# Moving a row-factor multiply from GpSimd to VectorE, four routing steps one sequence on, and factors stored in token order

## The chip, the cores and the metric

One core of one Trainium2 chip runs the whole program in one launch. The metric is device time in microseconds (us), the median of several runs; lower is better. Engines: TensorE (PE in the rows; PEld is its weight load), VectorE (DVE), ScalarE (ACT), GpSimd (POOL), SyncE (SP, which here only issues DMAs). Each has its own instruction queue, worked off in order; semaphores tie them together.

## The reference

64 sequences of 128 tokens and width 256, fp32. `x` gets cross attention with 16 heads on a layer-normed `x` and a context, then a mixture of 8 experts (two for each token), each with its residual.

```python
x = x + attn(_layernorm(x), ctx, ctx, Wq, bq, Wk, bk, Wv, bv, Wo, bo)
# attn: softmax(Q K^T / 4) V per head, 16 heads of 16, then @ Wo + bo
h = _layernorm(x)
probs = softmax(h @ kernel_router_DE)
weights, indices = top_k(probs, 2); norm = softmax(weights)
y_e = (silu(h @ gating[e]) * (h @ up[e])) @ down[e]
x = x + sum over the two experts of norm * y_e
```

The layer norms have no weights: `(x - mean) / sqrt(var + 1e-5)`.

## The kernel before

The program is written out engine by engine, each with its own instruction list and hand-set waits. It has two stages. In the **attention stage** (0 to about 535 us) 16 groups `g` of four sequences `b` = 0 to 3 are worked, `i = 4 g + b` being the sequence's number; the function `stage_a` of each engine lists what it does in each sequence. In the **expert stage** (from about 540 us) tiles of tokens sorted by expert go through gate, up and down products.

One sequence: TensorE computes `scores` of sequence i (operand `heads`: queries and keys that SyncE's `spread_keys` and `spread_queries` lay out by DMA one sequence ahead, L314). VectorE takes the row maxima from PSUM (`row_max`, L1121), TensorE transposes them (`swap_max`, L641), VectorE takes them off the queries (`q_less`, L1128), TensorE computes the scores transposed (L649), ScalarE takes exponentials (`probs`, L962). One sequence later TensorE multiplies with the values (L660) and VectorE divides by the sums (`attn`, L1142) and turns the result (`attnT`, L1149); two sequences later comes the output product and VectorE's residual (L1155). Behind `attnT`, at the end of each of its sequences, VectorE does small pieces of the routing of group g - 2 (`route_shift`, `route_first` at b = 0, `route_second`, `route_third` at b = 1, `route_fourth` at b = 2; each operation waits for the one before), and only then `row_max` of the next sequence.

Layer norm 1 is split. The means go into centred `wq`; the factors `rstd` (one for each token) scale `xT_sb`, a second copy of `x` that is loaded transposed (width on partitions, tokens along the free axis), into `xnT`, from which the queries of the next group are computed. The factors stand one for each partition, and must stand along the free axis and on every partition. So VectorE takes statistics of group g + 2 in sequence 3 (`first_stats`, `first_eps`); GpSimd takes the power -1/2 (`root`, L468) in the same sequence; SyncE stores `rstd` (128 partitions x 4) to a DRAM row `rstd_rows` at b = 0 of the next group (`store_rstd`, L324), issues the spreads for the next sequence, waits for the store's landing, loads the row back repeated on all partitions (`repeat_rstd`, L331, into the upper half of `xn`) and issues `load_xT` (L296). At b = 1 GpSimd multiplies (`scale_xT`, L488), which `queries(g + 1, 0)` of TensorE at b = 2 wait for.

```python
nc.gpsimd.tensor_tensor(xnT[:].rearrange("p c (b t) -> p c b t", t=TOK), xT_sb[:]...,
                        rstd_rep.rearrange("p (t b) -> p b t", b=GROUP).unsqueeze(1).broadcast_to([P, DC, GROUP, TOK]),
                        ALU.mult).then_inc(s_scaled, 1)
```

GpSimd's list at b = 1: some `write_rows` (indirect DMAs of finished rows), `root2` (L472, the power for layer norm 2), `scale_xT`; at b = 2 `keep_x` (L481), which waits for VectorE's `shift2` (L1116). In group 0 the store and the repeat of group 1's factors are issued at b = 1, and VectorE's list has one more operation behind `attnT`: it centres `wq` (L1431), for which TensorE's scores of sequence 2 wait.

In all matmul rows the line is that of a helper (L602 `product`, L635 `scores`, L641 `swap_max`, L649 `scores_swapped`, L660 `attend`).

## Time and profile before

| | |
|---|---|
| three runs | 1248.34, 1250.63, 1252.39 us, median 1250.63 |
| the profiled execution | 1254.71 us, span 1252.9 us, mean granted clock 0.989 |
| PE busy | 1192.4 us (95%), 10878 instructions |
| DVE busy | 688.4 us (55%), 1800 |
| ACT busy | 504.7 us (40%), 806 |
| POOL busy | 471.4 us (38%), 371 |
| L488, the multiply on POOL | 15 times, 2865 ns mean, 43.0 us |

The span runs from the first to the last instruction. The trace gives each instruction its start and length, and what its engine waited for just before it (in square brackets in the timeline). The granted clock is that of TensorE: 1.00 is 2.4 GHz, 0.5 is 1.2 GHz, and a stretch's value is the mean over it.

### The profile page before, as it was taken

The numbers are of one execution on the slowest core, as the hardware profiler recorded it, in microseconds if no ns is written. First come the engines' busy times: TensorE is split into PE (matmuls) and PEld (weight loads), VectorE is DVE, ScalarE is ACT, GpSimd is POOL, SyncE is SP. The second block draws the span as 40 slices with busy tenths as digits, with TensorE's granted clock in tenths as the row PEclk, the third lists the DMA queues.
The fourth block names the chain that finished last, engine by engine and source line by source line (L and its number), as shares of the span: only waits on it lengthen the run. The fifth ranks groups of instructions, "written<-read, shape, count | busy, mean of one in ns | idle before, by whom it ended". The sixth has DMA issues, their size and how long they took to land.

```text
span 1252.9 us, 29993 instructions
## 1 busy us (share of the span) xinstructions
PE 1192.4 (95%) x10878; PEld 965.4 (77%) x10879; DVE 688.4 (55%) x1800; ACT 504.7 (40%) x806; POOL 471.4 (38%) x371
## 2 busy tenths in 40 slices
PE   7999899999989999899999999999999999999997
PEld 6666566666666656678888888888888888888997
DVE  3688889898989998864463222222222222222332
ACT  3355455554545545455422222222222222222442
POOL 3322444444444444215554433333332222222322
PEclk9999999999999999999999999999999999999999
DMA  6554555555565644335444433333333334333432
GB/s 177 132 151 140 163 167 176 176 169 168 177 174 170 168 137 131 88 65 97 83 78 77 77 51 51 52 51 53 51 51 51 51 51 52 52 52 43 52 52 35
DMA packets 180751, 125.01 MB, mean 100 GB/s; under 512 B 106240, under 2 KB 161792, under 8 KB 180640
## 3 DMA queue, kind: packets, MB, share of 16 engines
q1 hardware_dynamic: 153152, 85.37, 27.8%
q0 software_dynamic: 26400, 37.09, 17.3%
q8 instruction: 73, 1.20, 0.4%
q10 hardware_dynamic: 1088, 1.05, 0.3%
q14 instruction: 38, 0.31, 0.1%
HBM read 61.18 MB, written 45.49 MB: 85 GB/s over the span
## 4 chain that ended last, share of the span: by engine, by line
PE 57%; DVE 1%; DMA 1%; issue 0%; POOL 0%; ACT 0%; SPq 0%; POOLq 0%; DVEq 0%
PE banks L602 56%; DMA out<-x_sb,token 1%; DVE row_max L1121 1%; PE banks L635 0%; DMA heads<-qT 0%; DVE att_rows L1134 0%; PE banks L641 0%; PE banks L660 0%; DVE q_less L1128 0%; PE banks L649 0%; POOL out L549 0%; DVE attn L1142 0%; ACT qT L950 0%; DVE xnT L1351 0%; DVE x_sb L1477 0%
## 5 line engine op out<-in xcount | busy, mean ns | idle before, releaser
L549 POOL DMA_INDIRECT out<-x_sb,token x135 | 210.5, 1560 | 415.1 <-DVE x_sb L1477 347.7
L1471 DVE TENSOR_TENSOR heads<-qT,banks 128x1024 f32<-128x1024 f32 (+1 forms) x75 | 83.6, 1115 | 340.3 <-PE banks L602 332.1
L968 ACT ACTIVATE qT<-banks 128x1024 f32<-128x1024 f32 (+1 forms) x75 | 70.4, 938 | 462.7 <-PE banks L602 443.0
L602 PE MATMUL banks<-down_sb,heads 128*128 x1080 | 245.5, 379 | 0.9 <-DVE heads L1471 0.9
L602 PE MATMUL banks<-xnT,kT 128*128 128x256 f32 (+1 forms) x1216 | 242.8, 357 | 0.6 <-DVE xnT L1351 0.6
L602 PE MATMUL banks<-xnT,probs 128*128 128x256 f32 (+1 forms) x1184 | 238.5, 359 | 0.0
L602 PEld LDWEIGHTS banks<-xnT,kT 128*128 128x128 f32 x1216 | 212.1, 190 | 25.9 <-issue 0.7
L602 PEld LDWEIGHTS banks<-xnT,probs 128*128 128x128 f32 x1184 | 208.4, 190 | 25.1
L602 PEld LDWEIGHTS banks<-down_sb,heads 128*128 128x128 f32 x1080 | 204.0, 190 | 28.2 <-issue 1.1
L496 POOL DMA_INDIRECT sorted_x<-xn,slots_now x128 | 125.5, 980 | 238.8 <-PE banks L660 82.0
L1121 DVE TENSOR_REDUCE row_max<-banks 128x16 f32<-128x2048 f32 x64 | 146.5, 2289 | 30.8 <-PE banks L635 29.3
L962 ACT ACTIVATE probs<-banks 128x512 f32<-128x512 f32 (+1 forms) x192 | 128.2, 740 | 49.3 <-PE banks L649 49.3
L1477 DVE TENSOR_SCALAR x_sb<-banks,weight 128x256 f32<-128x256 f32 x135 | 59.8, 480 | 123.5 <-PE banks L602 106.3
L649 PEld LDWEIGHTS banks<-q_less,heads 32*128 32x128 f32 x2048 | 67.3, 197 | 38.1 <-issue 29.5
L649 PE MATMUL banks<-q_less,heads 32*128 32x128 f32 x2048 | 79.8, 295 | 2.8 <-DVE q_less L1128 2.8
L635 PE MATMUL banks<-heads 32*128 32x128 f32 x2048 | 71.8, 276 | 8.8 <-DMA heads<-qT 7.6
L602 PE MATMUL banks<-wo_sb,attnT 128*128 128x265 f32 x256 | 74.1, 412 | 1.0
L635 PEld LDWEIGHTS banks<-heads 32*128 32x128 f32 x2048 | 64.7, 188 | 13.4 <-issue 13.4
L660 PEld LDWEIGHTS banks<-probs,v_aug 128*32 128x32 f32 x2048 | 52.0, 109 | 27.6 <-issue 27.0
L602 PE MATMUL banks<-xnT,wq_sb 128*128 128x512 f32 (+1 forms) x136 | 66.9, 621 | 3.3 <-issue 2.5
L660 PE MATMUL banks<-probs,v_aug 128*32 128x128 f32 x2048 | 69.2, 276 | 0.0
L602 PE MATMUL banks<-wv_sb,ctxT_sb 128*128 128x256 f32 x256 | 65.9, 380 | 0.4 <-ACT probs L962 0.4
(191 smaller groups left out, 1229.1 us busy)
## 6 DMA issues: line engine op xcount, KB each, us to landing
xn<-sorted_x SPq DMA_DIRECT2D x240, 64.0 KB
x_sb<-in_x SPq DMA_DIRECT2D x16, 512.0 KB, 4.4
ctxT_sb<-in_ctx SPq DMA_DIRECT2D x16, 512.0 KB
heads<-kT SPq DMA_DIRECT2D x128, 64.0 KB
heads<-qT SPq DMA_DIRECT2D x128, 64.0 KB
xT_sb<-in_xT SPq DMA_DIRECT2D x16, 512.0 KB
out<-x SPq DMA_DIRECT2D x16, 512.0 KB
gate_sb<-_L_ffn_kernel_gating_EDF SPq DMA_DIRECT2D x8, 512.0 KB
```

Source lines behind the costliest of these rows:

```text
L496: pool.indirect_dma_start(out=sorted_x[:, :], out_offset=bass.IndirectOffsetOnAxis(ap=slots_now[:, g % 2, i:i + 1], axis=0), in_=xn2[:, g ...
L549: pool.indirect_dma_start(out=out[:, :], out_offset=bass.IndirectOffsetOnAxis(ap=token[:, v, h:h + 1], axis=0), in_=ys[:, 2 * u + h, :], i ...
L602: last = nc.tensor.matmul(dst, lhsT, rhs, start=(i == 0), stop=(i == len(pairs) - 1))
L635: last = nc.tensor.matmul(score_banks(i)[:, j, c * TOK:(c + 1) * TOK], q_heads[strip(j), i % 2, c, :], k_heads[strip(j), i % 2, c, :], sta ...
L649: last = nc.tensor.matmul(score_banks(i)[:, j, c * TOK:(c + 1) * TOK], k_heads[strip(j), i % 2, c, :], q_less[strip(j), c, :], start=True, ...
L660: last = nc.tensor.matmul(bank[32 * j:32 * j + 32, q * TOK:(q + 1) * TOK], v_aug[:, i % 3, 4 * q + j, :], probs[:, j, c, :], start=True, s ...
L962: nc.scalar.activation(probs[:, j:j + n].rearrange("p j h t -> p j (h t)"), score_banks(i)[:, j:j + n], ACT.Exp, scale=DK ** -0.5).then_in ...
L968: nc.scalar.activation(gatedT[:, 0:w * F], all_banks[:, 1024 * place:1024 * place + w * F], ACT.Silu).then_inc(s_silu, 1)
L1121: nc.vector.reduce_max(row_max[:].rearrange("p (j r a) -> p j r a", r=16, a=2)[:, :, 0:4, 1], score_banks(i).rearrange("p j (h t) -> p j h ...
L1471: nc.vector.tensor_tensor(fusedT[:, u, 0:w * F], gatedT[:, 0:w * F], gate_up[:, 1024:1024 + w * F], ALU.mult).then_inc(s_fuse, 1)
L1477: last = nc.vector.tensor_scalar(ys[:, 2 * u + h, :], work[:, 0, h * D:(h + 1) * D], weight[:, v, h:h + 1], None, ALU.mult)
```

## The change

Three edits. `scale_xT` moves from GpSimd's list to VectorE's, at b = 1 behind `turn_attn` (`attnT`) and ahead of all routing steps; it has the same three waits. The store writes the factors in token order, `(b t)` instead of `(t b)`, so that both operands of the multiply are read in order. `route_third` (four operations on 128x32) moves from b = 1 to b = 2, ahead of `route_fourth`. A wait of `early_table(1)` on the multiply, which now precedes it in the same list, goes.

```diff
             def store_rstd(g):
                 sp.wait_ge(s_rstd, g + 1)
-                sp.dma_start(rstd_rows[g].rearrange("(t b) -> t b", b=GROUP), rstd[:],
+                sp.dma_start(rstd_rows[g].rearrange("(b t) -> t b", t=TOK), rstd[:],
                              allow_slow_non_contiguous=True).then_inc(s_rstd_out, 16)
...
-                    if b == 1 and nxt:
-                        scale_xT(g + 1)
                     if b == 3 and far:
                         root(g + 2)
...
+            def scale_xT(g):
+                dve.wait_ge(s_piece, g * 4)
+                dve.wait_ge(s_xT, (g + 1) * 16)
+                dve.wait_ge(s_rstd_rep, g * 16)
+                nc.vector.tensor_tensor(xnT[:], xT_sb[:], rstd_rep.unsqueeze(1).broadcast_to([P, DC, GROUP * TOK]),
+                                        ALU.mult).then_inc(s_scaled, 1)
...
                         turn_attn(i - 1)
+                    if b == 1 and nxt:
+                        scale_xT(g + 1)
...
                     if b == 1 and prev2 and nxt:
                         route_second(g - 2)
+                    if b == 2 and prev2 and nxt:
                         route_third(g - 2)
-                    if b == 2 and prev2 and nxt:
                         route_fourth(g - 2)
...
                     if b == 2 and g == EARLY_GROUPS + 2:
-                        dve.wait_ge(s_scaled, GROUPS - 1)
                         dve.wait_ge(s_up_to, 2)
```

VectorE's list at the end of a second sequence (b = 1) of a middle group, before and then with the change; `xn` in the multiply is the repeated factors. Lines behind L491 of the old file have other numbers in the new one.

```order
L1149 STREAM_TRANSPOSE attnT<-attn 128x256
L1191 SCALAR_TENSOR_TENSOR rest<-picks,prob 128x32
L1192 TENSOR_REDUCE total<-prob 128x4
L1193 TENSOR_REDUCE second<-rest 128x4
L1194 RECIPROCAL share<-total 128x4
L1198 TENSOR_TENSOR tied<-rest,second 128x32
L1199 TENSOR_TENSOR tied<-tied,first_rank 128x32
L1200 TENSOR_REDUCE xn<-tied 128x4
L1201 TENSOR_TENSOR picks<-tied,xn 128x32
L1166 TENSOR_TENSOR raw_mean<-router_consts,x_sum 128x32
```

```order
L1146 STREAM_TRANSPOSE attnT<-attn 128x256
L1104 TENSOR_TENSOR xnT<-xT_sb,xn 128x1024
L1188 SCALAR_TENSOR_TENSOR rest<-picks,prob 128x32
L1189 TENSOR_REDUCE total<-prob 128x4
L1190 TENSOR_REDUCE second<-rest 128x4
L1191 RECIPROCAL share<-total 128x4
L1163 TENSOR_TENSOR raw_mean<-router_consts,x_sum 128x32
```

The multiply (L1104) has come in behind `attnT`, and the four operations of `route_third` (L1198 to L1201 of before) have gone. They stand in VectorE's list at the end of the third sequence (b = 2), again before and then with the change:

```order
L1149 STREAM_TRANSPOSE attnT<-attn 128x256
L1206 TENSOR_TENSOR chosen<-picks 128x32
L1209 TENSOR_REDUCE newly<-chosen 128x8
L1210 SCALAR_TENSOR_TENSOR gap<-second,share 128x4
L1121 TENSOR_REDUCE row_max<-banks 128x4x4
```

```order
L1146 STREAM_TRANSPOSE attnT<-attn 128x256
L1195 TENSOR_TENSOR tied<-rest,second 128x32
L1196 TENSOR_TENSOR tied<-tied,first_rank 128x32
L1197 TENSOR_REDUCE xn<-tied 128x4
L1198 TENSOR_TENSOR picks<-tied,xn 128x32
L1203 TENSOR_TENSOR chosen<-picks 128x32
L1206 TENSOR_REDUCE newly<-chosen 128x8
L1207 SCALAR_TENSOR_TENSOR gap<-second,share 128x4
L1118 TENSOR_REDUCE row_max<-banks 128x4x4
```

Here the four (now L1195 to L1198) stand ahead of `route_fourth` and of the next `row_max`. The third place is VectorE's second sequence in group 0, with the change; the multiply has come in between `attnT` and the centring of `wq`, which stood next to each other:

```order
L1139 TENSOR_TENSOR attn<-att_rows,inv_sum 128x4x4x16
L1146 STREAM_TRANSPOSE attnT<-attn 128x256
L1104 TENSOR_TENSOR xnT<-xT_sb,xn 128x1024
L1430 SCALAR_TENSOR_TENSOR wq_sb<-banks,wq_sb 128x512
L1118 TENSOR_REDUCE row_max<-banks 128x4x4
```

## Rows read from the trace of the kernel before

**Rows 1.** The chain that ended last: start us, length us, what.

```profile
626.97 611.31 PE banks L602 x3048
```

**Rows 2.** Waits from 60 to 505 us (total, times, longest), then PE's timeline.

```profile
PE banks L641 <- DVE row_max L1121: 24.5, 15, 2.4
...
100.52 1.45 PE L635 MATMUL banks<-heads 32*128 32x128 f32 x32 [0.76 <-DMA heads<-qT]
128.07 0.33 PE L641 MATMUL banks<-ident,row_max 128*128 128x128 f32 x1 [0.56 <-DVE row_max L1121]
428.68 1.17 PE L635 MATMUL banks<-heads 32*128 32x128 f32 x32 [0.88 <-DMA heads<-qT]
```

**Rows 3.** Timeline of group 8, second to third sequence: start, length, [idle before <-releaser].

```profile
294.43 1.30 POOL L472 TENSOR_TENSOR rstd<-var_eps,minus_half 128x4 f32<-128x4 f32 x1
294.86 0.45 DVE L1149 STREAM_TRANSPOSE attnT<-attn 128x256 f32<-128x256 f32 x1
295.23 0.15 DVE L1191 SCALAR_TENSOR_TENSOR rest<-picks,prob 128x32 f32<-128x32 f32 x1
295.72 2.85 POOL L488 TENSOR_TENSOR xnT<-xT_sb,xn 128x1024 f32<-128x1024 f32 x1
295.82 2.81 DVE L1198 TENSOR_TENSOR tied<-rest,second 128x32 f32<-128x32 f32 x1
...
299.34 0.19 DVE L1166 TENSOR_TENSOR raw_mean<-router_consts,x_sum 128x32 f32<-128x32 f32 x1
...
299.75 2.28 DVE L1121 TENSOR_REDUCE row_max<-banks 128x16 f32<-128x2048 f32 x1
...
302.09 0.33 PE L641 MATMUL banks<-ident,row_max 128*128 128x128 f32 x1 [2.17 <-DVE row_max L1121]
```

**Rows 4.** The tile `tied`: its held operation, duration ns min/median/max.

```profile
L1198 DVE TENSOR_TENSOR tied<-rest,second x16: 191/2809/2836, 102.2 to 614.4; 128x32 f32<-128x32 f32 x16
```

**Rows 5.** Timeline of group 7, third to fourth sequence.

```profile
270.15 0.33 PE L641 MATMUL banks<-ident,row_max 128*128 128x128 f32 x1 [2.18 <-DVE row_max L1121]
...
272.24 1.17 PE L649 MATMUL banks<-q_less,heads 32*128 32x128 f32 x32
...
274.38 2.29 DVE L1121 TENSOR_REDUCE row_max<-banks 128x16 f32<-128x2048 f32 x1 [0.44 <-PE banks L635]
...
278.55 0.75 DVE L1128 TENSOR_TENSOR q_less<-heads,banks 128x256 f32<-128x256 f32 x2 [0.22 <-PE banks L641]
```

**Rows 6.** Third sequences of groups 3, 7, 14: busy us, then clock (PEclk), DMA share, GB/s.

```profile
135.98:144.16 8.18, 5.84 (x71) 3.78 (x72) 5.48 (x16) 3.93 (x8) 3.39 (x2) 0.79 0.42 145
267.81:274.38 6.57, 4.39 (x79) 2.87 (x72) 5.49 (x16) 3.94 (x8) 3.40 (x2) 1.00 0.30 96
498.04:506.28 8.24, 5.90 (x71) 3.74 (x72) 6.95 (x19) 3.98 (x8) 3.38 (x2) 0.79 0.09 26
```

**Rows 7.** VectorE's groups by form: the expert stage's product.

```profile
L1471 DVE TENSOR_TENSOR heads<-qT,banks 128x1024 f32<-128x1024 f32 x60 | 73.3, 1221 | 300.6 <-PE banks L602 298.0 <-issue 2.6
```

**Rows 8.** Timeline of group 0, second to third sequence.

```profile
35.22 0.65 DVE L1431 SCALAR_TENSOR_TENSOR wq_sb<-banks,wq_sb 128x512 f32<-128x512 f32 x1
...
36.57 1.07 PE L635 MATMUL banks<-heads 32*128 32x128 f32 x32
...
40.48 2.85 POOL L488 TENSOR_TENSOR xnT<-xT_sb,xn 128x1024 f32<-128x1024 f32 x1 [5.96 <-DMA xn<-rstd_rows]
...
40.54 0.33 PE L641 MATMUL banks<-ident,row_max 128*128 128x128 f32 x1
...
46.51 1.61 PE L649 MATMUL banks<-q_less,heads 32*128 32x128 f32 x32
```

**Rows 9.** SyncE's timeline: issue of `bo_col`, then of group 8's store and repeat.

```profile
8.52 0.47 SPq L348 DMA_DIRECT2D bo_col<-in_L_xattn_bo  x1
...
281.72 0.34 SPq L324 DMA_DIRECT2D rstd_rows<-rstd  x1
...
285.08 0.34 SPq L331 DMA_DIRECT2D xn<-rstd_rows  x1
```

More of the change, by code:

```diff
@@ L482, in keep_x @@
                                         ALU.add).then_inc(s_xbo, 1)
-            def scale_xT(g):
-                pool.wait_ge(s_piece, g * 4)
-                pool.wait_ge(s_xT, (g + 1) * 16)
-                pool.wait_ge(s_rstd_rep, g * 16)
-                nc.gpsimd.tensor_tensor(xnT[:].rearrange("p c (b t) -> p c b t", t=TOK), xT_sb[:].rearrange("p c (b t) -> p c b t", t=TOK),
-                                        rstd_rep.rearrange("p (t b) -> p b t", b=GROUP).unsqueeze(1).broadcast_to([P, DC, GROUP, TOK]),
-                                        ALU.mult).then_inc(s_scaled, 1)
             def write_rows(g, part):
```

## The prediction

> **What bounds the kernel now.** I read the chain of waits first. From 627 to 1238 us it is one row of TensorE products, 611 us in 3048 instructions [rows 1]. That is the expert stage; the change touches none of its instructions, so I leave it out. All that follows lies in the attention stage, up to about 535 us, where four sequences make a group and TensorE and VectorE pass each sequence back and forth.
>
> Next I asked who keeps TensorE waiting there. Between 60 and 505 us it waits 24.5 us, in 15 pieces, for `row_max` of VectorE [rows 2]. One of the 15 stands in a second sequence (0.56 us, at 128.07 [rows 2]); by the timeline the other 14 stand in the third sequence of groups 1 to 14, 0.7 to 2.4 us each, 24.0 us together. So one place in the group is late, and the timeline of group 8 shows why [rows 3]. VectorE ends its second sequence's softmax work with `attnT` at 295.31 and turns to the routing of an older group. GpSimd begins its multiply L488 at 295.72 (2.85 us). At 295.82 VectorE starts L1198, an operation on 128x32 elements; it takes 2.81 us and ends with the multiply. Over the run L1198 has a least time of 191 ns and a median of 2809 [rows 4]. It is held in groups 3 to 14; in groups 1 and 2, where the order of arrival differs a little, the neighbours L1166 and L1191 are held in its place. `row_max` of the third sequence, which ought to start when the scores are there, starts at 299.75 because VectorE is only then free, and TensorE stands until 302.09, 2.17 us [rows 3]. The next rows say that this is local: in the third sequence `row_max` of the fourth waits 0.44 us for TensorE, and `q_less` of the fourth another 0.22 [rows 5], so there VectorE has time to spare.
>
> A second cost hangs on the same pause. A third sequence takes 6.57 us at a granted clock of 1.00, and 8.18 to 8.24 at 0.79 [rows 6]; in six of the groups (3, 4, 8, 10, 13, 14) part of it runs at 1.2 instead of 2.4 GHz, each time right after TensorE had stood 2.2 to 2.4 us for `row_max`. VectorE is in no hurry there (`row_max` of the fourth waits for TensorE), so the 1.6 us are on the path.
>
> **The change, part by part.**
>
> *The multiply leaves GpSimd.* L1198 to the start of L1166 takes 299.34 - 295.82 = 3.52 us [rows 3]. All of it leaves the second sequence: the 2.6 us of being held, since nothing holds it any more, and the four small operations of `route_third`, some 0.22 us from start to start. The multiply comes: 1024 elements a partition, both inputs in SBUF. No such operation of VectorE stands in this trace. The nearest row is the expert stage's product of the same shape and type, one input in PSUM, 1221 ns [rows 7]; I take 1.22 and 0.03 for the gap. The far end would be GpSimd's 2.85, which would leave 0.6 us of gain a group. So VectorE ends its second sequence 3.52 - 1.25 = 2.27 us earlier. TensorE gains at most what it stood: of the 24.0 us some 0.5 stay where it stood longer than 2.27. **-23.5 us.** GpSimd's 15 multiplies cost nothing by themselves: it waits for VectorE's `shift2` behind each.
>
> From the row, L1198 started 0.10 us behind the multiply and ended with it. The Trainium skill, SBUF — State Buffer, section "Who interferes with whom", says that a VectorE instruction with two SBUF inputs and a GpSimd instruction that reads SBUF exclude each other for the whole instruction, whichever comes first; for L488 and L1198 the trace agrees (2.81 of 2.85 us). The same rule speaks against the new place: GpSimd's `root2`, L472, runs from 294.43 to 295.73 and would hold the moved multiply for 0.42 us, in the eight groups with the longest pauses some 3.4 us, and the sum would give 1229.4. Here the rows differ: L1191, with two SBUF inputs, starts at 295.23 inside L472 and takes 0.15 us [rows 3]. I go by the row and add nothing.
>
> *The clock.* If TensorE no longer stands 2.2 us there, I see no reason for the six drops: 6 x 1.6 = **-9.6 us.** This is the least certain term; the far end is zero.
>
> *`route_third` goes one sequence on.* Four operations of 0.22 us, 0.9 us, now stand behind `attnT` of the third sequence. 0.44 and 0.22 of it go into the waits of [rows 5]; 0.24 is left, in groups 2 to 14: **+3.1 us.** Its readers, the places product in the fourth sequence and ScalarE's exponential of the gap, come over 1 us later and don't wait. Far ends: 0 and 0.9 x 13 = 11.7.
>
> *Group 0.* Here VectorE arrives before the factors. It is free by 35.22, where it now centres `wq` (0.65 us); GpSimd waited 5.96 us and began at 40.48 [rows 8]. VectorE now stands there instead, and behind it in its queue is the centring, on which TensorE's scores of the third sequence wait. They started at 36.57; they will start near 40.48 + 1.22 + 0.65 = 42.35. From them to the swap it took 40.54 - 36.57 = 3.97 us, so the swap comes at 46.3 instead of 40.54. There TensorE waited for the multiply, and its next score product came at 46.51; now it needn't wait, and from swap to product takes 2.09 us (270.15 to 272.24 [rows 5]): 48.4, and some 0.4 more if part of it runs at 1.2 GHz. **+2.3 us**, with 1 and 5 as bounds.
>
> *The factors in token order.* The store still moves 2 KB, but as 512 pieces of 4 bytes instead of 128 of 16. Its issue on SyncE takes 0.34 us; one of 256 pieces of 4 bytes (`bo_col`) takes 0.47 [rows 9], which is 0.13 for 128 pieces, or 0.39 for the 384 more. SyncE waits for the store's landing before it issues the repeat, 285.08 - 281.72 = 3.36 us after it [rows 9]. Behind the repeat stand the load of `xT` and, from the next sequence on, the spreads of keys and queries. I take the landing as 0.5 us later, near the issue rows; the far ends are nothing and four times the 3.36 us, 10 us more. VectorE doesn't feel 0.5: it comes to the multiply at 295.31, 10 us behind the repeat's issue. Who feels it is TensorE where it waits for spread queries at the third sequence's scores: five groups, 100.52 the first and 428.68 the last, up to 0.9 us [rows 2]. 5 x 0.5 there and 0.5 in group 0: **+3.0 us.** The dropped wait on `s_scaled` ahead of `early_table(1)` costs and gains nothing: the multiply it guarded is now earlier in the same queue.
>
> Sum: -23.5 - 9.6 + 3.1 + 2.3 + 3.0 = -24.7 us. The profiled execution took 1254.71 us (span 1252.9), 4.1 above the median of the three runs, 1250.63; it would come to 1230.0, the median to 1225.9, so **1226 us**.
>
> **The rivals.**
>
> *The transfers become the bound of the third sequence* (1237 us, chance 0.15). In the five groups just named the pause at the swap was only 0.7 to 1.1 us, since the queries came late and TensorE itself with them. If the store lands 2 us later, not 0.5, these lose 7.5 more and group 0 1.5 more; the other nine lose what exceeds their slack, which I estimate at 1.75 us (between nothing, as in the five, and the 3.36 us that a small store takes [rows 9]), so 2 together: 1226 + 11. For it: the repeat, `xT` and an expert weight go out together and the spreads queue behind them. Against it: in the other nine groups the queries are there before TensorE asks.
>
> *The clock drops stay or come elsewhere* (1226 + 9.6 = 1236 us, chance 0.10). For it: two groups with nearly the same pause show no drop, group 7 among them (2.18 us, then a clock of 1.00 [rows 5, 6]), so the pause alone doesn't decide. Against it: all six stand right behind it.
>
> *The small pieces are slow: slower than before* (1267 us, chance 0.05). If the store lands d us later, the five groups and group 0 lose d each and the other nine d - 1.75. At d = 4 that is 6 x 4 + 9 x 2.25 = 44 us against the 27.7 that the other terms give: 1250.6 - 27.7 + 44 = 1267. It decides from d = 2.9 on (15 d - 15.75 = 27.7), where the store would take about twice its 3.36 us. For it: four times the pieces, each of 4 bytes. Against it: the issue rows, and that the bytes are the same. In a sentence apart: the Trainium skill, DMA: Bandwidth & Descriptors, section "Why small descriptors are slow (HBM only)", names a fixed overhead for each packet and fixed metadata for each operation, which speaks for this rival; no row here shows a store of 4-byte pieces.
>
> *The change doesn't do what it says* (1250 us, chance 0.05): VectorE's own multiply is slow or is held as L1198 was, by `root2` or another GpSimd operation, for as long as it saves. Against it: the rows of L1191.
>
> **How the numbers follow.** The forecast, 1226, has 0.65. Its own bounds: nothing for store and `route_third` gives 1220, group 0 at its least 1219; the far end of `route_third` 1235. The two middle rivals lie at 1237 and 1236. The range 1217 to 1238 holds these three cases but for the corners, about 0.85. A measurement of this kernel tells about 0.3% (3.8 us) from no change. Faster by more than that: 0.65 + 0.15 + 0.10 + a little of the last rival = 0.92; within it 0.03; slower 0.05.
>
> **What the profile after would show.** Right: no POOL multiply; a DVE multiply of 128x1024 of some 1.22 us, x15; the three tied operations all near 0.19 us in every group, at the end of the third sequence; TensorE's wait for `row_max` at the third swap under 0.3 us a group; a granted clock of 1.00 from 60 to 505 us; in group 0 VectorE waiting some 5 us for the repeat and the scores at 42 us. Wrong: a DVE multiply with waits on the repeat in later groups, or TensorE's waits for spread queries well over 0.9 us (the store); pauses at the third swap that stay above 1 us with VectorE long free (the transfers); clock drops at new places; `row_max` of the fourth sequence starting over 0.5 us behind its scores (`route_third`).

## The result and the profile after

The changed kernel takes 1333.05 us (median of 10 runs, 1330.07 to 1335.21) against 1250.93 us before (10 runs beside them): a ratio of 1.0651, 95% interval 1.0632 to 1.0669. It is 82 us slower; the forecast was 1226 us, with a range that ended at 1238. The profiled execution has a span of 1334.3 us.

The chain of waits, in the page of the changed kernel, names a newcomer. The first line gives shares of the span by engine, the second by line:

```profile
PE 70%; DMA 11%; DVE 9%; issue 5%; SPq 3%; POOL 1%; ACT 0%; DVEq 0%; POOLq 0%
PE banks L592 61%; DMA heads<-qT 9%; PE banks L625 3%; PE banks L650 3%; SPq L314 2%; PE banks L639 2%; DVE att_rows L1131 1%; DVE row_max L1118 1%; DVE stats L1083 1%; DMA rstd_rows<-rstd 1%; DVE q_less L1125 1%; POOL rstd L468 1%; PE banks L631 1%; PE banks L679 1%; DMA out<-x_sb,token 1%
```

L625 is the product of the scores (L635 before), `heads<-qT` the spreading of the queries. The waits from 60 to 600 us (total, times, longest), of the changed kernel:

```profile
PE banks L625 <- DMA heads<-qT: 67.3, 18, 6.1
...
PE banks L631 <- DVE row_max L1118: 1.1, 2, 0.6
...
SPq L331 <- DMA rstd_rows<-rstd: 73.5, 12, 7.4
```

The wait that the change was aimed at, TensorE's for `row_max` [rows 2], is gone: 1.1 us is left. TensorE now waits 67 us for queries instead, up to 6.1 us at a time: the sign that the prediction had named for a slow store. SyncE waits 73.5 us for the landing of the factors' store (2.5 us before). The timeline around the start of group 7, whose store carries the factors of group 8, shows how the two belong together:

```profile
292.71 0.37 SPq L324 DMA_DIRECT2D rstd_rows<-rstd  x1
...
293.18 1.11 SPq L314 DMA_DIRECT2D heads<-kT  x2
...
294.38 1.18 SPq L314 DMA_DIRECT2D heads<-qT  x2
...
303.05 0.34 SPq L331 DMA_DIRECT2D xn<-rstd_rows  x1
...
304.55 2.09 PE L625 MATMUL banks<-heads 32*128 32x128 f32 x32 [5.66 <-DMA heads<-qT]
...
306.75 2.29 DVE L1118 TENSOR_REDUCE row_max<-banks 128x16 f32<-128x2048 f32 x1 [5.81 <-PE banks L625]
```

Read it from the top. The store in token order is issued in 0.37 us, against 0.34 before. The repeat, which waits for its landing, goes out 10.34 us later. Over groups 1 to 14 it goes out 8.2 to 10.4 us behind the store, 9.5 in the mean; before it was 2.9 to 4.3, 3.4 in the mean. The spreads of the second sequence's keys and queries are issued 0.5 to 1.7 us behind the store, and they too aren't there: TensorE stands 5.66 us and its scores begin at 304.55. Such a pause, mostly 4.4 to 6.1 us, stands ahead of the second sequence's scores in 13 groups; in group 5 a pause of 5.5 us stands a little earlier, ahead of a product of `ctxT_sb`. A second cost hangs on it, seen in the stretches from one `row_max` to the next (length, busy times, then PEclk, DMA share, GB/s):

```profile
292.90:306.75 13.85, 8.19 (x110) 5.85 (x111) 7.09 (x22) 4.30 (x9) 2.00 (x2) 0.88 0.80 89
306.75:316.34 9.59, 9.59 (x127) 6.58 (x128) 7.13 (x19) 2.98 (x8) 3.93 (x4) 0.82 0.72 229
```

With the pause the granted clock drops to 1.2 GHz for part of both stretches, 0.88 and 0.82 in the mean: L625 takes 2.09 us at 304.55, behind the pause, and 1.17 at 291.67, ahead of it. The other parts of the change are there as intended (the tiles' lines, ns min/median/max):

```profile
L1104 DVE TENSOR_TENSOR xnT<-xT_sb,xn x15: 1182/1183/1225, 48.5 to 576.9; 128x1024 f32<-128x1024 f32 x15
```

```profile
L1195 DVE TENSOR_TENSOR tied<-rest,second x16: 149/150/193, 133.8 to 695.6; 128x32 f32<-128x32 f32 x16
```

The multiply takes 1.18 us on VectorE, and the `tied` operation that was held for 2809 ns [rows 4] takes 150. In group 0 the late landing strikes too:

```profile
30.11 0.59 SPq L324 DMA_DIRECT2D rstd_rows<-rstd  x1
...
42.97 0.34 SPq L331 DMA_DIRECT2D xn<-rstd_rows  x1
...
48.45 1.23 DVE L1104 TENSOR_TENSOR xnT<-xT_sb,xn 128x1024 f32<-128x1024 f32 x1 [12.94 <-DMA xn<-rstd_rows]
49.59 0.68 DVE L1430 SCALAR_TENSOR_TENSOR wq_sb<-banks,wq_sb 128x512 f32<-128x512 f32 x1
...
50.38 2.09 PE L625 MATMUL banks<-heads 32*128 32x128 f32 x32 [13.43 <-issue]
```

VectorE stands 12.94 us for the factors, the centring of `wq` behind it, and TensorE's scores start at 50.38 instead of 36.57 [rows 8].

From the starts of `row_max` in VectorE's timeline one can take how long each sequence of a group lasts (mean over groups 3 to 13, from one start to the next). Here is the table for all kernels that were timed; the experiments come back to it. The last column is the start of the fourth sequence of group 0.

| kernel | first | second | third | fourth | a group, us | group 0, 4th |
|---|---|---|---|---|---|---|
| before | 8.19 | 9.92 | 7.30 | 7.50 | 32.91 | 49.1 |
| changed | 13.85 | 9.57 | 7.22 | 6.98 | 37.63 | 60.5 |
| e2, store alone | 12.77 | 10.65 | 6.56 | 7.51 | 37.50 | 55.9 |
| e1, old store | 8.28 | 8.33 | 7.11 | 7.00 | 30.71 | 53.2 |
| e3, old store, third part back | 8.23 | 9.26 | 6.57 | 7.43 | 31.50 | 53.6 |
| e4, third part alone | 8.29 | 9.01 | 7.03 | 7.02 | 31.35 | 46.8 |
| e8, e1 with the first multiply later | 8.29 | 8.36 | 7.13 | 7.01 | 30.79 | 50.9 |
| e5, store behind spreads | 10.71 | 14.15 | 7.91 | 6.98 | 39.75 | 61.9 |
| e10, store on ScalarE's queue | 11.83 | 9.82 | 7.38 | 6.96 | 35.99 | 57.2 |
| e7, turned store | 8.27 | 7.58 | 7.10 | 7.05 | 30.01 | 51.7 |
| e11, turned, third part back | 8.19 | 8.33 | 6.57 | 7.49 | 30.59 | 51.8 |
| e12, turned, multiply on GpSimd | 8.27 | 8.31 | 7.02 | 7.02 | 30.61 | 46.9 |
| e14, turned, first multiply on GpSimd | 8.27 | 7.48 | 7.08 | 7.06 | 29.89 | 46.6 |

The last `row_max` of the attention stage starts at 535.06 us before and at 616.17 after: 81.1 of the 81.4 us by which the two profiled spans differ arise ahead of it. The first sequence of a group, across which the spreads stand behind the store, has grown by 5.66 us.

### The profile page after: what moved, and what is told of

It is laid out like the page before. It is cut to its first block, busy times and chain, and to the rows that moved or that the text cites. A ratio compares the mean times of both kernels' runs of the same rounds, so it can differ in the third digit from the quotient of the medians.

```text
span 1334.3 us, 30005 instructions
## 1 busy us (share of the span) xinstructions
PE 1220.8 (91%) x10878; PEld 988.4 (74%) x10879; DVE 666.6 (50%) x1815; ACT 502.3 (38%) x806; POOL 426.6 (32%) x356
## 3 DMA queue, kind: packets, MB, share of 16 engines
q1 hardware_dynamic: 158912, 85.37, 27.7%
## 4 chain that ended last, share of the span: by engine, by line
PE 70%; DMA 11%; DVE 9%; issue 5%; SPq 3%; POOL 1%; ACT 0%; DVEq 0%; POOLq 0%
PE banks L592 61%; DMA heads<-qT 9%; PE banks L625 3%; PE banks L650 3%; SPq L314 2%; PE banks L639 2%; DVE att_rows L1131 1%; DVE row_max L1118 1%; DVE stats L1083 1%; DMA rstd_rows<-rstd 1%; DVE q_less L1125 1%; POOL rstd L468 1%; PE banks L631 1%; PE banks L679 1%; DMA out<-x_sb,token 1%
## 5 line engine op out<-in xcount | busy, mean ns | idle before, releaser
L625 PE MATMUL banks<-heads 32*128 32x128 f32 x2048 | 84.3, 308 | 82.6 <-DMA heads<-qT 67.7
L625 PEld LDWEIGHTS banks<-heads 32*128 32x128 f32 x2048 | 74.8, 214 | 88.5 <-issue 88.4
L592 PE MATMUL banks<-wo_sb,attnT 128*128 128x265 f32 x256 | 88.3, 475 | 2.3 <-DVE attnT L1146 2.3
L639 PEld LDWEIGHTS banks<-q_less,heads 32*128 32x128 f32 x2048 | 63.8, 188 | 35.6 <-issue 26.0
L639 PE MATMUL banks<-q_less,heads 32*128 32x128 f32 x2048 | 76.2, 285 | 4.0 <-DVE q_less L1125 3.3
L1125 DVE TENSOR_TENSOR q_less<-heads,banks 128x256 f32<-128x256 f32 x128 | 48.0, 417 | 58.7 <-PE banks L631 41.5
L592 PE MATMUL banks<-wv_sb,ctxT_sb 128*128 128x256 f32 x256 | 75.6, 423 | 0.4 <-ACT probs L952 0.4
L946 ACT ACTIVATE v_aug<-banks 128x256 f32<-128x256 f32 x64 | 24.6, 384 | 135.8 <-PE banks L592 114.9
```

Of the source, the lines that this page charges most:

```text
L592: last = nc.tensor.matmul(dst, lhsT, rhs, start=(i == 0), stop=(i == len(pairs) - 1))
L625: last = nc.tensor.matmul(score_banks(i)[:, j, c * TOK:(c + 1) * TOK], q_heads[strip(j), i % 2, c, :], k_heads[strip(j), i % 2, c, :], sta ...
L639: last = nc.tensor.matmul(score_banks(i)[:, j, c * TOK:(c + 1) * TOK], k_heads[strip(j), i % 2, c, :], q_less[strip(j), c, :], start=True, ...
L1125: nc.vector.tensor_tensor(q_less[:, c:c + 2, :], q_heads[:, i % 2, c:c + 2, :], bank[:, 0:TOK].unsqueeze(1).broadcast_to([P, 2, TOK]), ALU ...
```

## The experiments

Theory S: the store is to blame, its many pieces of 4 bytes land late and the next spreads with them. Rival M: VectorE's own multiply, or the moved routing, costs the time. The kernels are compared with the kernel before, run beside them on the same chip.

**e1: the change with the old store,** so that VectorE reads the factors with a step of four.

```diff
-                sp.dma_start(rstd_rows[g].rearrange("(b t) -> t b", t=TOK), rstd[:],
+                sp.dma_start(rstd_rows[g].rearrange("(t b) -> t b", b=GROUP), rstd[:],
...
-                nc.vector.tensor_tensor(xnT[:], xT_sb[:], rstd_rep.unsqueeze(1).broadcast_to([P, DC, GROUP * TOK]),
+                nc.vector.tensor_tensor(xnT[:].rearrange("p c (b t) -> p c b t", t=TOK), xT_sb[:].rearrange("p c (b t) -> p c b t", t=TOK),
+                                        rstd_rep.rearrange("p (t b) -> p b t", b=GROUP).unsqueeze(1).broadcast_to([P, DC, GROUP, TOK]),
```

> The changed kernel with the store of before (128 pieces of 16 bytes), VectorE's multiply reading the repeated factors with a step of four. Theory S (the store of 4-byte pieces costs all of it: it lands some 9 us after its issue, and the queries of the second sequence land behind it): 1222 to 1235 us, no wait of TensorE for spread queries over 1 us, L1104 near 1.2 us. Rival M (the multiply's place in VectorE's list costs it, since VectorE, TensorE and the repeat now wait on each other): still above 1310 us, with the pauses ahead of the second sequence's scores in place.

Measured 1230.74 us, ratio 0.9847 (0.9814 to 0.9881): as S said. Without the new store the change is 20 us faster than before. One number missed: the multiply takes 2.00 us with the step of four, not 1.2 (VectorE's groups by form):

```profile
L1104 DVE TENSOR_TENSOR xnT<-xT_sb,xn 128x1024 f32<-128x1024 f32 x15 | 30.0, 2000 | 4.4 <-DMA xn<-rstd_rows 4.4
```

**e2: the kernel before with the new store alone.** The multiply stays on GpSimd, which reads in token order.

```diff
-                sp.dma_start(rstd_rows[g].rearrange("(t b) -> t b", b=GROUP), rstd[:],
+                sp.dma_start(rstd_rows[g].rearrange("(b t) -> t b", t=TOK), rstd[:],
...
-                                        rstd_rep.rearrange("p (t b) -> p b t", b=GROUP).unsqueeze(1).broadcast_to([P, DC, GROUP, TOK]),
+                                        rstd_rep.rearrange("p (b t) -> p b t", t=TOK).unsqueeze(1).broadcast_to([P, DC, GROUP, TOK]),
```

> The kernel before with the token-order store alone; the multiply stays on GpSimd and reads in order. Theory S: 14 pauses of 5 to 6 us and group 0, against a gain that is gone: 1335 to 1360 us. Rival M: about 1250 us, since nothing was put on VectorE.

Measured 1327.75 us, ratio 1.0617 (1.0595 to 1.0638). S in direction, 7 us under its range. The new store alone loses 76.8 us with nothing put on VectorE: M falls. On top of the other parts it costs more: the changed kernel takes 102.3 us longer than e1, from which it differs by the store and the order in which the multiply reads. Reading in order, GpSimd's multiply takes 2.35 us instead of 2.86 [rows 3].

**e3: e1 with `route_third` back in the second sequence,** and **e4: the kernel before with only `route_third` moved.** Both move the same line, in opposite directions:

```diff
                     if b == 1 and prev2 and nxt:
                         route_second(g - 2)
+                    if b == 2 and prev2 and nxt:
                         route_third(g - 2)
-                    if b == 2 and prev2 and nxt:
                         route_fourth(g - 2)
```

> As e1_old_store, but route_third back in the second sequence: the multiply's move alone. If the 0.9 us of route_third are cheaper in the third sequence, as the prediction has it (0.24 us a group on the path there against up to 0.9 in the second), this takes 3 to 10 us more than e1_old_store. If VectorE has no spare time in the third sequence, it takes the same or less.

> The kernel before with route_third alone moved to the third sequence. GpSimd's multiply stays, and holds the next VectorE operation with two SBUF inputs (L1166) instead of L1198. By the prediction's terms: 0.9 us leaves the second sequence of 13 groups, 0.24 comes back in the third: 1240 to 1246 us, L1166 near 2.8 us. If what is held doesn't matter to the path, 1250.

e3: 1239.34 us, ratio 0.9907 (0.9887 to 0.9927), 8.6 over e1, as expected. e4: 1232.40 us, ratio 0.9852 (0.9832 to 0.9872): a gain of 18.5 us with the multiply still on GpSimd, where I expected 5 to 11. The multiply still holds an operation of VectorE, now L1166:

```profile
L1166 DVE TENSOR_TENSOR raw_mean<-router_consts,x_sum x16: 149/2818/2841, 66.9 to 551.2; 128x32 f32<-128x32 f32 x16
```

The table shows where the gain lies: the second sequence loses the 0.9 us of the four operations (9.92 to 9.01), the third pays 0.46 over the 6.57 of e3, the fourth gets 0.41 of that back, and of the clock's drops [rows 6] one is left, at 502 us. Another 2.3 us of the difference between the two profiled executions lie in group 0, which this edit doesn't touch.

**e5: the changed kernel with the store issued behind the spreads.**

```diff
-                    if b == 0 and nxt and g > 0:
-                        store_rstd(g + 1)
                     if i == 1:
                         load_xT(1)
...
                     if 0 < i < SEQS - 1:
                         spread_queries(i + 1)
+                    if b == 0 and nxt and g > 0:
+                        store_rstd(g + 1)
```

> The changed kernel with the token-order store issued behind the two spreads of its sequence instead of ahead of them. Theory S1 (the harm is that the spread queries stand behind the store in the same queues): the pause ahead of the second sequence's scores goes (5 us x 14, some 70 us), but the repeat comes 2 us later and VectorE's multiply and the third sequence's spreads may now wait: 1250 to 1290 us. Theory S2 (the harm is SyncE's own wait for the landing, 85.7 us in the changed kernel, with all its later issues behind it): about the same as the changed kernel, 1325 to 1345 us.

Measured 1365.79 us, ratio 1.0912 (1.0861 to 1.0962): slower than either expectation, and than the change. Group 7 in its timeline:

```profile
305.84 0.59 SPq L324 DMA_DIRECT2D rstd_rows<-rstd  x1
317.26 0.34 SPq L331 DMA_DIRECT2D xn<-rstd_rows  x1
317.70 0.38 SPq L296 DMA_DIRECT2D xT_sb<-in_xT  x1
...
325.24 0.65 PE L679 MATMUL banks<-xT_sb,wr_sb 128*32 128x128 f32 x16 [2.96 <-DMA xT_sb<-in_xT]
```

The waits for queries fall to 13.1 us between 60 and 505 us (56.9 in the change), but from the store to the repeat it still takes 9.8 to 12.3 us, and what is queued behind SyncE's wait (`xT`, a weight, the third sequence's spreads) now comes too late: TensorE's routing product L679 waits 48.7 us for `xT` in nine groups. The order in the queue only chooses who pays.

**e10: the changed kernel with the store on ScalarE's queue.**

```diff
-                sp.wait_ge(s_rstd, g + 1)
-                sp.dma_start(rstd_rows[g].rearrange("(b t) -> t b", t=TOK), rstd[:],
+                act.wait_ge(s_rstd, g + 1)
+                act.dma_start(rstd_rows[g].rearrange("(b t) -> t b", t=TOK), rstd[:],
...
```

> The changed kernel with the same token-order store, but issued by ScalarE on its own queue at the head of the first sequence. Theory Q (the pause ahead of the second sequence's scores comes from the queries' place behind the store in SyncE's queue): the scores' waits for queries (67 us in the first eight groups of the changed kernel) fall under 15 us; the repeat still follows the store by 9 us, so that VectorE's multiply may come to wait for it up to 2 us in a group: 1222 to 1255 us. Theory E (the small pieces hold the engines for every queue): the waits stay, 1300 to 1335 us.

Measured 1307.50 us, ratio 1.0486 (1.0457 to 1.0515): 25.5 us less than the change, but theory Q, which gave 1222 to 1255, falls. In group 7 (L617 is the scores' product here):

```profile
275.61 1.18 SPq L314 DMA_DIRECT2D heads<-qT  x2
275.67 0.39 ACTq L914 DMA_DIRECT2D rstd_rows<-rstd  x1
285.49 0.34 SPq L326 DMA_DIRECT2D xn<-rstd_rows  x1
...
285.92 1.49 PE L617 MATMUL banks<-heads 32*128 32x128 f32 x32 [4.08 <-DMA heads<-qT]
```

Queries issued on SyncE's queue beside a store on ScalarE's still arrive only about when the store ends, and TensorE waits 48.4 us for them from 60 to 600 us, against 67.3 in the change (the 67 us of the expectation are those of all groups, not of the first eight).

**e6, e9, e13: the store by itself.** Behind the end of a kernel stand two rounds of small transfers, each issued when the one before has landed. Their source is 4 columns of 128 partitions; e6 stands on e1, the others on e7, and each ran once. The core of e6:

```diff
+                put(probe_rows[r, 0:TOK * GROUP].rearrange("(t b) -> t b", b=GROUP), four)
+                put(probe_rows[r + 1, 0:TOK * GROUP].rearrange("(b t) -> t b", t=TOK), four)
+                put(pitch(r + 2, 16), four)
+                put(pitch(r + 3, 128), four)
+                put(probe_rows[r + 4, 0:TOK].rearrange("(t b) -> t b", b=1), four[:, 0:1])
+                spread_probe()
+                put(probe_rows[r + 5, 0:TOK * GROUP].rearrange("(b t) -> t b", t=TOK), four, wait_it=False)
+                spread_probe()
```

> e1_old_store with stores and spreads at the very end, one at a time on an idle core, each waited for; nothing is left out. If the time goes by the number of pieces: 128 x 16 bytes about 2.5 us from issue to the next issue, 512 x 4 bytes about 10 us, and the same with the pieces 64 or 512 bytes apart; 128 x 4 bytes about 2.5 us. If it is that neighbouring pieces share a line of memory: 512 pieces spread 512 bytes apart land in 3 to 4 us. A spread alone about 3 us; behind a store of 512 x 4 bytes it lands with the store (10 us or more) if it queues behind it, after 3 us if not.

> The kernel with the turned store, and behind its end two rounds of eight small transfers on their own, so that only their landing times matter. Known from the first probe: 512 pieces of 4 bytes land in 9.1 us when they lie close together, in 2.8 us when 64 bytes apart, 128 pieces close together still take 7.6 us. Theory L (pieces that fall into the same 64 bytes go one behind another, about half a microsecond each, and different stretches side by side): with a pitch of 8, 16 and 32 bytes 512 pieces land in 4 to 5, 2.5 to 3 and 2.5 to 3 us; 64 pieces close together take 7 to 8 us and even 16 pieces in 64 bytes take 7 to 8 us. Theory B (the stretch is 512 bytes, and its pieces go one behind another, 0.06 us each): 8 bytes of pitch 4 to 5 us, 64 pieces 4 us, 16 pieces 2 us. Last pair: the slow store on ScalarE's queue, issued some 1.5 us ahead of a spread on SyncE's. Theory Q (a later transfer waits only behind its own queue): the spread lands in 2 to 3 us. Theory E (the small pieces hold the DMA engines for all queues): it lands in 7 to 9 us.

> The kernel with the turned store, and behind its end two rounds of eight small stores on their own; the fifth and seventh are the old order's 128 pieces of 16 bytes (1.4 us alone), the eighth 128 touching pieces of 4 bytes (7.6 us). Open is what makes touching pieces slow. Theory L (how many pieces share 64 bytes): 128 pieces of 4 bytes 64 or 16 bytes apart land in 1.3 to 1.8 us, 8 bytes apart (eight share) in 2.5 to 4; 128 touching pieces of 8 bytes (eight share) also 2.5 to 4; 32 touching pieces of 4 bytes about 6. Theory W (only whether pieces touch, whatever their number in a stretch): all with a gap under 2 us, also at 8 bytes apart, and the touching pieces of 8 bytes 5 to 8 us.

From issue to landing, us, both rounds (the median column of the DMA view, over a window that holds one issue):

| store | pieces | distance of starts | landing |
|---|---|---|---|
| old order | 128 of 16 B | 16 B | 1.4, 1.4 (e6); 1.7, 1.9 (e13) |
| token order | 512 of 4 B | 4 B | 9.1, 9.4 |
| | 512 of 4 B | 8 B | 4.2, 3.8 |
| | 512 of 4 B | 16 B | 2.9, 2.4 |
| | 512 of 4 B | 32 B | 1.9, 1.8 |
| | 512 of 4 B | 64 B | 1.7, 1.8 (e9); 2.8, 2.7 (e6, next behind the slow one) |
| | 512 of 4 B | 512 B | 1.8, 1.8 |
| | 128 of 4 B | 4 B | 7.6, 7.5 (e6); 7.2, 7.1 (e13) |
| | 64 of 4 B | 4 B | 6.2, 6.4 |
| | 32 of 4 B | 4 B | 3.5, 3.6 |
| | 16 of 4 B | 4 B | 1.3, 1.3 |
| | 128 of 4 B | 8 B | 3.3, 3.1 |
| | 128 of 4 B | 16 B or 64 B | 1.4, 1.4 each |
| | 128 of 8 B | 8 B | 3.0, 2.8 |

So it is not the number of pieces: 512 of them, far apart, land in 1.8 us. It is not that they are small either, nor that they touch: touching pieces of 16 bytes are among the fastest rows. By these rows a store is slow whose pieces crowd into the same short stretch of memory: with four pieces to 64 bytes, 1.4 us for 128; with eight, 3 (by distance and by size alike); with sixteen, 7. That is theory L of e13 for the pitches, and W falls. But L isn't the whole: 16 pieces in one stretch of 64 bytes should have been as slow as 128 in eight, and took 1.3 us; 32 took 3.5 where about 6 was expected. Theory B of e9 misses too, since by it an 8-byte pitch and 64 touching pieces would have cost the same. What in the memory path makes the crowd slow stays open.

The other question, what a spread does behind the store, is answered by e6. SyncE's timeline, and below the landings of the spread alone (issued at 1259.33) and of the one behind the store (issued at 1261.67):

```profile
1259.33 0.50 SPq L438 DMA_DIRECT2D heads<-qT  x1
1261.26 0.37 SPq L438 DMA_DIRECT2D probe_rows<-minus_half  x1
1261.67 0.52 SPq L438 DMA_DIRECT2D heads<-qT  x1
```

```profile
heads<-qT SPq DMA_DIRECT2D x1, 64.0 KB, 1.9
...
heads<-qT SPq DMA_DIRECT2D x1, 64.0 KB, 8.4
```

The store issued at 1261.26 lands 8.6 us later, at 1269.9; the spread, 1.9 us alone, at 1270.1. In e9 the store goes on ScalarE's queue at 1232.74, the spread on SyncE's at 1235.19:

```profile
probe_rows<-minus_half ACTq DMA_DIRECT2D x1, 2.0 KB, 9.9
...
heads<-qT SPq DMA_DIRECT2D x1, 64.0 KB, 7.8
```

Both end at 1242.6 and 1243.0: theory E of e9, as in e10. The Trainium skill, DMA: Bandwidth & Descriptors, section "Queues, rings and completion order", says that a transfer's semaphore increment lands only after every earlier write of the same DMA engine, across its queues; the trace agrees, as the landing of the spread follows the store's within 0.4 us on either queue. Whether the spread's data comes late or only its signal, the traces don't show. The Trainium skill, on the same page, section "Specifications", puts the least size for full rate at 512 bytes, with read-modify-write below it; by that alone all rows of the table would be slow. Pieces of 16 bytes, or of 4 bytes far apart, land in 1.4 to 1.8 us, so here the measurement decides: size alone doesn't make a store slow.

**e7: turn the factors first.** VectorE transposes them in blocks of 32x32 (0.20 us), behind the first sequence's `row_max`, and the store goes out as 16 pieces of 128 bytes, in four transfers. `xT` and the weight are issued ahead of it, the repeat behind it.

```diff
+            def turn_rstd(g):
+                wait(dve, s_rstd, g + 1)
+                wait(dve, s_rstd_out, (g - 1) * 64)
+                nc.vector.transpose(rstd_turned[:], rstd_wide[:]).then_inc(s_rstd_t, 1)
...
-                sp.dma_start(rstd_rows[g].rearrange("(b t) -> t b", t=TOK), rstd[:],
-                             allow_slow_non_contiguous=True).then_inc(s_rstd_out, 16)
+                sp.wait_ge(s_rstd_t, g)
+                for q in range(4):
+                    sp.dma_start(rstd_rows[g].rearrange("(b q j) -> q b j", q=4, j=32)[q], rstd_turned[32 * q:32 * q + GROUP, :],
+                                 allow_slow_non_contiguous=True).then_inc(s_rstd_out, 16)
...
```

> The changed kernel with the factors turned by VectorE (a 32x32 transpose of 128x32 behind the first sequence's row_max) and stored in token order as 16 pieces of 128 bytes by four DMAs; SyncE issues the load of xT and the weight ahead of the store. If the pieces are what costs, the multiply reads in order (1.18 us instead of 2.01 in e1_old_store) and nothing waits: 1220 to 1231 us. If the later store (VectorE must turn first) delays the third sequence's queries or the multiply: 1235 us or more, with waits there.

Measured 1219.16 us, ratio 0.9750 (0.9710 to 0.9791), faster than before by 31.6 us and just under the expected range. It differs from the change by the order of SyncE's issues too, so the 114 us between them aren't the store's alone. Its timeline in group 8:

```profile
271.43 1.37 SPq L328 DMA_DIRECT2D rstd_rows<-rstd_turned  x4
277.30 0.35 SPq L335 DMA_DIRECT2D xn<-rstd_rows  x1
...
281.70 1.18 DVE L1115 TENSOR_TENSOR xnT<-xT_sb,xn 128x1024 f32<-128x1024 f32 x1
```

The repeat goes out 5.9 us behind the first store (four issues among them), and the multiply waits for nothing, here and in all groups but group 0 (4.3 us). TensorE's waits for queries from 60 to 505 us are 2.2 us.

**e11: e7 with `route_third` back** (the edit of e3) and **e12: e7 with the multiply on GpSimd,** in token order.

```diff
-                dve.wait_ge(s_rstd_rep, g * 16)
-                nc.vector.tensor_tensor(xnT[:], xT_sb[:], rstd_rep.unsqueeze(1).broadcast_to([P, DC, GROUP * TOK]),
+                pool.wait_ge(s_rstd_rep, g * 16)
+                nc.gpsimd.tensor_tensor(xnT[:], xT_sb[:], rstd_rep.unsqueeze(1).broadcast_to([P, DC, GROUP * TOK]),
...
```

> The kernel with the turned store (multiply on VectorE at 1.18 us), with the third part of the routing moved back into the second sequence. Theory T (the second sequence is the one where VectorE is late and the third has slack, so that whatever leaves the second is gained): the four operations there cost up to 0.9 us in 13 groups; since the second sequence of the turned kernel leaves TensorE only 3.0 us of waiting for the row maxima in all, it has some slack itself, so 3 to 10 us more than with them moved, 1222 to 1229 us. Theory P (the prediction's sum: moving them costs 3.1 us): 1214 to 1218 us.

> The kernel with the turned store and the moved third part, but the multiply stays on GpSimd, reading the factors in token order (2.35 us there in the run with the store alone). Theory V (the multiply's place on VectorE is worth most of the sum): over 1235 us, as GpSimd's multiply again holds an operation of VectorE. Theory T (with the third part moved, the operation that is held stands where VectorE has time, so that the multiply's engine hardly matters): 1222 to 1232 us, near the 1232 of the kernel with that part moved alone and 0 to 8 us better, since GpSimd reads in order 0.5 us faster.

e11: 1227.44 us, ratio 0.9808 (0.9785 to 0.9830). e12: 1222.27 us, ratio 0.9765 (0.9742 to 0.9788). Both as theory T had it; the intervals of e12 and e7 overlap. TensorE's waits for `row_max` from 60 to 505 us are 12.3 us in e11, 13.1 in e12, 3.0 in e7 and 24.5 before [rows 2]. In e12 the multiply still holds an operation, at the end of the second sequence:

```profile
281.04 2.35 POOL L484 TENSOR_TENSOR xnT<-xT_sb,xn 128x1024 f32<-128x1024 f32 x1
...
281.13 2.31 DVE L1176 TENSOR_TENSOR raw_mean<-router_consts,x_sum 128x32 f32<-128x32 f32 x1
```

So VectorE loses 2.12 us there (2.31 less the 0.19 of a free one, L1174 in e7) where the multiply itself would have taken it 1.18, and the second sequence is 0.73 us longer than in e7: some 10 us over 14 groups. Against that stands group 0, where e12's fourth sequence starts 4.9 us earlier.

**e8: the first multiply behind the centring of `wq`,** on e1, and **e14: the first multiply on GpSimd,** on e7. Both want back the time of group 0.

```diff
-                    if b == 1 and nxt:
+                    if b == 1 and nxt and g > 0:
                         scale_xT(g + 1)
```

In e8 `scale_xT(1)` follows the centring in VectorE's list; in e14 it stands in GpSimd's, as in e12.

> e1_old_store with group 0's multiply behind the centring of wq instead of ahead of it. If the first group's 4 us (its fourth row_max at 53.2 us against 49.1 in the kernel before) come from the centring that stands behind the waiting multiply: 3 to 5 us less than e1_old_store, 1225 to 1228 us. If not, the same.

> The kernel with the turned store, where only the first of the 15 multiplies (in group 0, ahead of which VectorE stands for the factors with the centring of wq behind it) goes back to GpSimd, the other 14 stay on VectorE. From the row maxima's starts: the fourth sequence of group 0 starts at 51.7 us with the multiply on VectorE and at 46.9 with it on GpSimd, and a group from then on takes 30.0 us with it on VectorE and 30.6 on GpSimd. If both hold at once, 4 to 5 us less than the turned kernel: 1213 to 1217 us. Rival: the wait only moves to the swap of group 0, as in the kernel before, and is lost elsewhere: 1218 to 1221.

e8: 1229.95 us, ratio 0.9837 (0.9796 to 0.9879), 0.8 under e1: not to be told from it, so the 3 to 5 us were wrong. The fourth sequence of group 0 came at 50.9 instead of 53.2 us, but `row_max` of the third now stands behind the multiply. e14: 1212.26 us, ratio 0.9667 (0.9641 to 0.9694), just under the expected range and the fastest of all kernels here. Its group 0:

```profile
35.81 0.65 DVE L1454 SCALAR_TENSOR_TENSOR wq_sb<-banks,wq_sb 128x512 f32<-128x512 f32 x1
...
40.12 2.36 POOL L484 TENSOR_TENSOR xnT<-xT_sb,xn 128x1024 f32<-128x1024 f32 x1 [4.99 <-DMA xn<-rstd_rows]
...
46.60 2.29 DVE L1138 TENSOR_REDUCE row_max<-banks 128x16 f32<-128x2048 f32 x1 [1.05 <-PE banks L640]
```

The engine that has nothing queued behind waits for the factors, VectorE centres `wq` meanwhile, and the other 14 multiplies run on VectorE.

## Why the prediction was wrong

**The step that failed is the store's term**, "I take the landing as 0.5 us later, near the issue rows". The term was +3.0 us; against e1 the new store costs 102.3. By the table, its means taken for 14 groups, some 78 us of it lie in the first sequences (5.57 x 14), 17 in the second ones and 7 in group 0. The issue cost less than I worked out (0.03 us more, not 0.39), but the landing did not follow it: the repeat goes out 6.1 us later in the mean of groups 1 to 14, and by itself the store lands in 9.1 to 9.4 us, the old one in 1.4 to 1.9. I had written a far end of 10 us more, and then let the range end without it; only the rival "the small pieces are slow" carried it, with a chance of 0.05.

The 3.36 us of [rows 9], from which I scaled, weren't a landing. Between the store and the repeat of group 8 SyncE issued four spreads, and from 60 to 600 us it waited only 2.5 us, in six pieces, for the landing (kernel before):

```profile
282.16 1.11 SPq L314 DMA_DIRECT2D heads<-kT  x2
283.37 1.18 SPq L314 DMA_DIRECT2D heads<-qT  x2
```

```profile
SPq L331 <- DMA rstd_rows<-rstd: 2.5, 6, 0.8
```

So no row that I had showed how long such a store takes.

**Its second half failed too: who feels it.** I had the five third sequences where TensorE already waited for queries, and group 0. The spreads directly behind the store are those of the second sequence, and TensorE's scores wait for them in 13 groups. With the measured 6.1 us my rival's own formula gives 15 x 6.1 - 15.75 = 75.8 us, 1250.6 - 27.7 + 75.8 = 1299; the change took 1333. It was right that a late store makes the spreads late. Its victims weren't the right ones, and it left out the clock, which drops with pauses of 5 us as it did behind most of those of 2.2 (0.91 on average from 60 to 505 us, 0.98 before).

**The bound was read rightly.** The pause at the third sequence's swap is what the rest of the change removes: 24.5 us of waits before, 1.1 after (to 600 us), 3.0 in e7.

**The multiply's term, -23.5 us, fits in size and was too narrow in cause.** It took 1.18 us against the 1.22 that I took. No run gives the term alone: with the clock's it made -33.1, and e7, whose SyncE issues in another order too, gained 31.6 in spite of what group 0 and `route_third` cost it. But the 1.18 us need the token order: with the old order the multiply reads with a step of four and takes 2.00 us (e1). And its move isn't needed for most of the gain: with the multiply left on GpSimd, e4 gains 18.5 and e12 29.1 us. Both edits relieve the same place, the end of the second sequence, and their gains don't add: 11.6 us for the multiply with the old store (e3), 18.5 for the routing (e4), 20.2 for both (e1).

**The clock, -9.6 us: the drops went, where the store isn't slow.** In e1, e3, e4, e7, e11, e12 and e14 the granted clock from 60 to 505 us rounds to 1.00, even in e4, where pauses of up to 1.5 us remain; e1 and e4 keep one drop each (0.83 from 500 to 510 us).

**`route_third`, +3.1 us: mis-sized.** The third sequence grows by 0.53 us (6.57 to 7.10, e11 to e7), not 0.24, but the fourth shrinks by 0.44: some 1 us in 13 groups. The 0.75 us by which the second shrinks was in the multiply's term.

**Group 0, +2.3 us: right by the profile before, in part by luck.** The fourth sequence starts 2.6 us later in e7, and 4.1 in e1, whose multiply is slower by 0.8 us and whose repeat goes out 1.0 us later than e7's. But the profile before had a slow group 0. In e4, which differs from before only from group 2 on, the multiply starts 0.7 us earlier, the granted clock from 43 to 48 us is 1.00 instead of 0.66 (L649 took 1.61 us before [rows 8]), and the fourth sequence starts at 46.8 us instead of 49.1:

```profile
39.80 2.88 POOL L488 TENSOR_TENSOR xnT<-xT_sb,xn 128x1024 f32<-128x1024 f32 x1 [5.30 <-DMA xn<-rstd_rows]
...
44.66 1.17 PE L649 MATMUL banks<-q_less,heads 32*128 32x128 f32 x32
```

Against that, group 0 costs 4.9 us in e7, near the bound of 5. In e14 it starts at 46.6, 5.1 us ahead of e7.

All terms but the store's gave 1250.6 - 27.7 = 1222.9. The two kernels that keep them and mend the store lie around it, e1 at 1230.7 (the step of four) and e7 at 1219.2.

## What to carry to other kernels

Price a store by its landing and not by its issue, and look at how its pieces lie at the destination: if they are narrower than 16 bytes and crowd together, turn the data on an engine first (0.20 us here) and write runs. A late store takes along what is issued soon behind it, on another queue as well, so look at whose spreads come next before you look at who reads the data. Where the nearest row of the trace is of another kind than the cost in question, the far end belongs in the range.

## What the hardware showed that I had not expected

- 512 pieces of 4 bytes land in 9.1 to 9.4 us when they touch and in 1.8 us when they lie 512 bytes apart; 128 touching ones take as long as 7.1 to 7.6, 16 only 1.3.
- A spread of 64 KB that lands in 1.9 us alone lands 8.4 to 8.7 us after its issue when it follows such a store, and in 7.3 to 7.8 us when the store is on the other queue and 2.2 to 2.5 us older.
- A store issued when a slow one has just landed is slower itself: the pieces of 16 bytes take 2.3 to 2.5 us behind 32 touching pieces and 1.7 to 1.9 behind 128 pieces of 8 bytes (e13), 1.4 as the first of a round (e6).
- A multiply of 128x1024 elements that reads its factors with a step of four floats takes VectorE 2.00 us against 1.18 in order, and GpSimd 2.86 against 2.35.
